# Attention in three layers rebuilt around pairs of heads: row maxima, bias and operand layout

### Which function is being tuned?

```python
# layer 0: causal, relative bias that is constant from 128 positions on
att = jnp.einsum('bhtd,bhsd->bhts', q, k) / np.sqrt(D) + bias[None]
att = jnp.where(causal[None, None], -jnp.inf, att)
out = jnp.einsum('bhts,bhsd->bhtd', jax.nn.softmax(att, axis=-1), v)
# layer 1: causal, scores from outer products of two low-rank factors, 4 x 8 = 32 terms per head
# layer 3: all keys, no bias
scores = jnp.einsum('bhqd,bhkd->bhqk', q, k) / jnp.sqrt(HD)
ctx = jnp.einsum('bhqk,bhkd->bhqd', jax.nn.softmax(scores, axis=-1), v)
```

### Which lines change?

- Layers 0 and 3: two heads lie in one operand tile, on partitions 0 to 63 and 64 to 127, and the two heads' products of the first pass follow each other, each from its half of the contraction rows. The operands of layer 1 keep their 96 rows.
- First pass: two pairs of banks; one unit fills a bank for each of two heads, and one VectorE reduction takes the maxima of both. Bias (layer 0, one bf16 part) and mask (layer 1) are now added by TensorE matmuls of their own before the reduction.
- Maxima: two bf16 parts in place of three, turned by VectorE's 32 x 32 transpose, and sent by 8 small DMAs a group (4 in layer 1); TensorE's transposes and ScalarE's copy go. Constant rows of -1 in the key operand, written by GpSimd, replace the selector rows.
- Bias: split into bf16 parts as a line and laid out by DMA from memory; the reversal is done by the matmul that adds it. The flips, copies and splits during the first mixture go.
- One bank (in place of two) for all other products; some copies move from ScalarE to GpSimd or from VectorE to ScalarE; the first operands of a layer are written and read earlier.

```diff
-    def flip(self, pe, banks):
-        pe.wait_ge(self.tiled, 32)
-        for k in range(HEADS // 2):
-            for way in range(2):
-                if k >= 2:
-                    pe.wait_ge(self.copied if way else self.split_done, k - 1)
-                self.g.nc.tensor.matmul(banks[way][k % 2][:], self.g.flip[:],
-                                        self.tiles[:, way, 2 * k:2 * k + 2, :].rearrange("p h c -> p (h c)"),
-                                        start=True, stop=True).then_inc(self.flipped[way], 1)
...
+        lines = self.g.bias_lines.tensor
+        for n in range(PARTS):
+            act.dma_start(self.kq[:, :, n, :], bass.AP(lines, n * HEADS * self.L + 1, [[1, P], [self.L, HEADS], [1, 2 * P]])
+                          ).then_inc(self.tiled, 16)
+        act.dma_start(self.qk[:], bass.AP(lines, self.BACK * HEADS * self.L, [[1, P], [self.L, HEADS], [1, 2 * P]])
+                      ).then_inc(self.tiled, 16)
...
+    row_units = [[3], [2, 0], [1]] if causal else [[0], [1], [2], [3]]
...
+            q_op, k_op = sb("queries", [P, RING, PAIRS, T], BF16), sb("keys", [P, RING, PAIRS, T], BF16)
+            op_loads, max_loads = 4, 8
...
+        rows_bank = lambda k: 2 * (k % 2)
+        cols_bank = 4
+        o_bank, misc_bank = g.bank[6], g.bank[7]
...
-                        sp.dma_start(op[0:TERMS * HD, i, :, :],
-                                     g.terms[b % 2][side].rearrange("j (d h) t -> (j d) h t", h=HEADS)[:, GH * q:GH * (q + 1), :]
-                                     ).then_inc(op_loaded[i], 16)
-                    sp.dma_start(q_op[MAX_AT:MAX_AT + MAX_ROWS, i, :, :], zeros[MAX_AT:MAX_AT + MAX_ROWS, None, :]
-                                 .to_broadcast([MAX_ROWS, GH, T])).then_inc(op_loaded[i], 16)
+                        sp.wait_ge(first_written, 16 * 6)
+                    else:
+                        sp.wait_ge(written, 16 * 6 * (b + 1))
+                    for r in range(2):
+                        for side, op in enumerate((q_op, k_op)):
+                            stored = g.terms[b % 2][side][:, GROUP_ROWS * q:GROUP_ROWS * (q + 1), :].rearrange(
+                                "j (d p r) t -> r j d p t", d=HD, p=PAIRS)
+                            sp.dma_start(op[HALF * r:HALF * r + MAX_AT, i, :, :], stored[r]).then_inc(op_loaded[i], 16)
...
             def load_maxima(G):
-                sp.wait_ge(max_cols, G + 1)
-                dst = q_op[MAX_AT:MAX_AT + MAX_ROWS, G % RING, :, :] if split else \
-                    q_op[MAX_AT1:MAX_AT1 + MAX_ROWS, G % RING, 1, :, :]
-                sp.dma_start(dst, max_t[:, None, :].to_broadcast([MAX_ROWS, GH, T])).then_inc(max_loaded, 16)
+                sp.wait_ge(max_turned, G + 1)
+                i = G % RING
+                for quarter in range(4):
+                    queries = lambda rows: rows.rearrange("k p (t a c) -> k p t a c", t=GROUP, a=4)[:, :, :, quarter, :]
+                    if split:
+                        for r in range(2):
+                            at = 32 * quarter + GH * r
+                            sp.dma_start(queries(q_op[HALF * r + MAX_AT:HALF * r + K_ROWS, i, :, :]),
+                                         max_t[at:at + GH, G % 2, :]).then_inc(max_loaded[G % 2], 16)
+                    else:
+                        at = 32 * quarter
+                        sp.dma_start(queries(q_op[MAX_AT1:K_ROWS1, i, 1, :, :]),
+                                     max_t[at:at + MAX_PARTS * GH, G % 2, :]).then_inc(max_loaded[G % 2], 16)
...
+            def rows_unit(G, p, u):
+                i, k = G % RING, G * X + p * U + u
+                if k >= 2:
+                    pe.wait_ge(rows_taken, k - 1)
+                c0 = 0
+                for t in row_units[u]:
+                    query, w = slice(t * P, (t + 1) * P), keys_seen[t]
+                    for r in range(2):
+                        dst = g.psum[:, rows_bank(k) + r, c0:c0 + w]
+                        if split:
+                            half = slice(HALF * r, HALF * r + MAX_AT)
+                            mm = nc.tensor.matmul(dst, q_op[half, i, p, query], k_op[half, i, p, 0:w],
+                                                  start=c0 == 0, stop=kind == 3, skip_group_check=True)
+                        else:
+                            j = 2 * p + r
+                            nc.tensor.matmul(dst, q_op[0:3 * KR, i, 0, j, query], k_op[0:3 * KR, i, 0, j, 0:w],
+                                             start=c0 == 0, stop=False, skip_group_check=True)
+                    c0 += w
+                if kind == 3:
+                    mm.then_inc(rows_psum, 1)
+            def rows_bias(G, p, u):
+                k, c0 = G * X + p * U + u, 0
+                for t in row_units[u]:
+                    w = keys_seen[t]
+                    near = min(2 * P, w) if kind == 0 else P
+                    for r in range(2):
+                        dst = g.psum[:, rows_bank(k) + r, c0 + w - near:c0 + w]
+                        if kind == 0:
+                            h = GH * (G % GROUPS) + 2 * p + r
+                            mm = nc.tensor.matmul(dst, g.flipb[:], bias_qk[:, h, 2 * P - near:2 * P], start=False, stop=True, skip_group_check=True)
+                        else:
+                            mm = nc.tensor.matmul(dst, g.identb[:], g.mask_qk[:], start=False, stop=True, skip_group_check=True)
+                    c0 += w
+                mm.then_inc(rows_psum, 1)
+            def columns_unit(G, p, u, r):
+                i, k, j = G % RING, 2 * (G * X + p * U + u) + r, 2 * p + r
+                if k >= 2:
+                    pe.wait_ge(probs_ready, k - 1)
                 c0 = 0
                 for s in units[u]:
-                    dst = bank[:, c0:c0 + width[s]]
-                    q0 = first_query[s]
-                    key = slice(s * P, (s + 1) * P)
+                    dst = g.psum[:, cols_bank + r, c0:c0 + width[s]]
+                    key, query = slice(s * P, (s + 1) * P), slice(first_query[s], T)
                     if split:
-                        mm = nc.tensor.matmul(dst, k_op[0:K_ROWS, i, j, key], q_op[0:K_ROWS, i, j, q0:T],
-                                              start=True, stop=kind == 3)
+                        half = slice(HALF * r, HALF * r + K_ROWS)
+                        mm = nc.tensor.matmul(dst, k_op[half, i, p, key], q_op[half, i, p, query],
+                                              start=c0 == 0, stop=kind == 3, skip_group_check=True)
                     else:
-                        nc.tensor.matmul(dst, k_op[0:3 * KR, i, 0, j, key], q_op[0:3 * KR, i, 0, j, q0:T],
-                                         start=True, stop=False)
-                        nc.tensor.matmul(dst, k_op[0:MAX_AT1 + MAX_ROWS, i, 1, j, key],
-                                         q_op[0:MAX_AT1 + MAX_ROWS, i, 1, j, q0:T], start=False, stop=False)
-                        mm = nc.tensor.matmul(bank[:, c0:c0 + P], g.identb[:], g.mask_kq[:], start=False, stop=True)
+                        nc.tensor.matmul(dst, k_op[0:3 * KR, i, 0, j, key], q_op[0:3 * KR, i, 0, j, query],
+                                         start=c0 == 0, stop=False, skip_group_check=True)
+                        nc.tensor.matmul(dst, k_op[0:K_ROWS1, i, 1, j, key], q_op[0:K_ROWS1, i, 1, j, query],
+                                         start=False, stop=False, skip_group_check=True)
+                    c0 += width[s]
+                if kind == 3:
+                    mm.then_inc(cols_psum, 1)
+            def columns_bias(G, p, u, r):
+                c0 = 0
+                for s in units[u]:
                     if kind == 0:
-                        w = min(2 * P, width[s])
-                        for p in range(3):
-                            mm = nc.tensor.matmul(bank[:, c0:c0 + w], g.identb[:], bias_kq[:, h, p, 0:w],
-                                                  start=False, stop=p == 2)
+                        w, h = min(2 * P, width[s]), GH * (G % GROUPS) + 2 * p + r
+                        for n in range(PARTS):
+                            mm = nc.tensor.matmul(g.psum[:, cols_bank + r, c0:c0 + w], g.flipb[:], bias_kq[:, h, n, 0:w],
+                                                  start=False, stop=n == PARTS - 1, skip_group_check=True)
+                    else:
+                        mm = nc.tensor.matmul(g.psum[:, cols_bank + r, c0:c0 + P], g.identb[:], g.mask_kq[:],
+                                              start=False, stop=True, skip_group_check=True)
                     c0 += width[s]
                 mm.then_inc(cols_psum, 1)
...
+                for x in range(X):
+                    p, u = divmod(x, U)
+                    if R:
+                        rows_unit(n + 2, p, u)
+                    if C:
+                        if x == 0:
+                            pe.wait_ge(max_loaded[n % 2], 16 * max_loads * (n // 2 + 1))
```

(119 more changed lines are left out.)

754 lines of the change are left out of this document (368 added, 386 removed).

### What did one profiled run look like?

How to read it: one execution, slowest core, us unless ns; L and a number is a source line. 1 busy time by engine, 2 the same in 40 slices (tenths; PEclk the granted TensorE clock), 3 DMA queues, 4 the chain that set the end, 5 groups by cost and what they waited for, 6 DMA issues and landing times. The chain is left out here.

```text
span 1750.5 us, 23588 instructions
## 1 busy us (share of the span) xinstructions
PE 1276.2 (73%) x7882; PEld 726.2 (41%) x7890; DVE 965.6 (55%) x3384; ACT 662.0 (38%) x1306; POOL 429.8 (25%) x479
## 2 busy tenths in 40 slices
PE   2854999995667858999978775824915988887294
PEld 2542555663455524555544534423601222322163
DVE  4226777762024559787725496940066877774102
ACT  1521554552222135666542132301401665665041
POOL 5232101003230035444000031343521011011533
PEclk9985999997797967999989886856955899999597
DMA  9224421202520036555309000022324221210233
GB/s 237 81 83 95 98 75 37 66 21 56 165 81 32 1 97 191 171 163 158 108 6 139 1 7 1 1 73 62 112 57 102 61 71 33 61 31 8 86 111 107
DMA packets 135071, 137.47 MB, mean 79 GB/s; under 512 B 13487, under 2 KB 115475, under 8 KB 134960
## 3 DMA queue, kind: packets, MB, share of 16 engines
q1 hardware_dynamic: 119456, 114.44, 25.9%
q0 software_dynamic: 6656, 11.88, 2.1%
q10 hardware_dynamic: 8848, 9.76, 2.1%
HBM read 82.91 MB, written 48.39 MB: 75 GB/s over the span
## 5 line engine op out<-in xcount | busy, mean ns | idle before, releaser
L1827 ACT ACTIVATE att_probs<-bank 128x512 f32<-128x512 f32 (+1 forms) x640 | 335.9, 556 | 232.8 <-PE bank L1666 92.0
L1678 PE MATMUL bank<-att_keys,att_queries 96*128 96x512 bf16 (+3 forms) x512 | 179.3, 364 | 40.3 <-DMA att_queries<-att_zeros 26.2
L101 POOL TENSOR_TENSOR rstd<-var_eps,neg_half 128x4 f32<-128x4 f32 x52 | 53.3, 1025 | 591.5 <-DVE var_eps L92 591.5
L1933 DVE TENSOR_REDUCE att_maxima<-bank 128x1 f32<-128x512 f32 x256 | 162.3, 685 | 51.8 <-PE bank L1678 51.2
L1655 PE MATMUL bank<-att_queries,att_keys 96*128 96x512 bf16 (+3 forms) x512 | 176.2, 348 | 8.5 <-ACT att_probs L1827 6.2
L1693 PE MATMUL bank<-att_probs,att_values 128*32 128x512 f32 (+3 forms) x1536 | 165.9, 507 | 4.0 <-ACT att_context_t L1834 3.2
L747 POOL DMA_INDIRECT returned<-moe_out,moe_slot_tokens x112 | 108.0, 964 | 194.4 <-DVE moe_out L709 170.0
L136 PE MATMUL bank<-ident,normalised_rows 128*128 128x128 f32 x192 | 44.9, 378 | 144.5 <-DVE normalised_rows L110 128.7
L1935 DVE CUSTOM_DVE_ANT_0 bank<-bank,mask_qk 128x128 f32<-128x128 f32 (+3 forms) x256 | 121.5, 512 | 40.9 <-PE bank L1681 40.2
L646 ACT ACTIVATE moe_hidden<-bank,moe_b 128x320 f32<-128x320 f32 (+1 forms) x128 | 78.0, 609 | 132.4 <-PE bank L588 131.2
L595 PE MATMUL bank<-moe_w,moe_hidden 128*128 128x128 f32 (+1 forms) x896 | 110.5, 279 | 12.9 <-ACT moe_hidden L646 8.3
(11 more groups left out here) (248 smaller groups left out, 2362.5 us busy)
## 6 DMA issues: line engine op xcount, KB each, us to landing
score_terms<-att_parts SPq DMA_DIRECT2D x48, 384.0 KB, 3.1
moe_w<-l_w SPq DMA_DIRECT2D x64, 256.0 KB
moe_back<-returned SPq DMA_DIRECT2D x24, 256.0 KB, 4.3
att_queries<-score_terms SPq DMA_DIRECT2D x32, 192.0 KB
att_keys<-score_terms SPq DMA_DIRECT2D x32, 192.0 KB
att_queries<-score_terms SPq DMA_DIRECT2D x16, 384.0 KB, 4.3
att_keys<-score_terms SPq DMA_DIRECT2D x16, 384.0 KB, 5.6
dispatched<-untaken SPq DMA_DIRECT2D x2, 2064.0 KB, 28.0
```

What stands on the lines that cost most here:

```text
L1678: mm = nc.tensor.matmul(dst, q_op[0:K_ROWS, i, j, query], k_op[0:K_ROWS, i, j, 0:keys_seen[t]], start=True, stop=True)
L1827: nc.scalar.activation(probs[:, G % 2, j, at:at + w], cols_bank[k % CB][:, 0:w], ACT.Exp).then_inc(probs_ready, 1)
L1933: ins = nc.vector.tensor_reduce(best, bank[:], axis=AX, op=ALU.max)
```

### How long did it take before?

| | |
|---|---|
| time, median of 3 | 1741.5 us (1738.73 to 1744.66) |
| profiled execution: time, span | 1752.25 us, 1750.5 us |
| mean granted clock of TensorE | 0.86 of full speed |
| PE busy | 1276.2 us, 73% of the span, x7882 |
| PEld (weight loads) busy | 726.2 us, 41% |
| DVE (VectorE) busy | 965.6 us, 55% |
| ACT (ScalarE) busy | 662.0 us, 38% |
| POOL (GpSimd) busy | 429.8 us, 25% |
| first to last start of a row maximum, layer 0 (L1941) | 159.1 to 383.3 us |
| the same, layer 1 (L1935) | 655.9 to 875.1 us |
| the same, layer 3 (L1933) | 1336.6 to 1578.4 us |

### What happened to the run time?

Run time went down by 2.3%.

The changed kernel takes 1701.3 us (median of 4 runs, 1693.4 to 1709.5) against 1743.1 us for the kernel before beside it (1738.7 to 1747.1): a ratio of 0.9765, with a 95% interval of 0.9736 to 0.9793, or 41.8 us faster. The two profiled executions lie further apart, 1750.5 and 1699.1 us of span, so a stage table from them sums to 51.4 us: the profiled one of the kernel before took 1752.25 us, 9 us more than the median, and any of its stages can hold a part of that. "Row products" are the first pass, with queries on the partitions; a row or context product is dated by the start of its weight load.

The account below looks back on a forecast made before the run. TensorE was taken to set the pace in layers 0 and 1, with no engine full in layer 3. Terms of -42, -5, +12, -10 and -8 us sum to -53 from 1741.5: 1688 us, range 1630 to 1735.

Parts of the forecast that it names:

- Layer 3: Layer 3 attention: joint reduction and overlapping half-array products cut a pair from 2.03 to 1.7 us, -42 us.
- Layer 0: Layer 0 attention: bias products cost up to 42 us; halved passes, dropped transposes and fewer waits offset them, -5 us net.
- Layer 1: Layer 1 attention: 256 mask products on TensorE add 28 us, less dropped transposes and waits, +12 us net.
- Around the stages: Outside the attention stretches: work leaving the first mixture and the layers' starts, -18 us together.
- The flips': First mixture: flips, copies and splits leave it, about -10 us.
- The starts: Starts of the layers: zero fills and selectors are dropped, -8 us.
- The rival: Attention: halves don't overlap, one shared bank stalls TensorE; layer 3 gains only 10 us, about 1764 us; slower 0.09.

### Why was the prediction right, and where its terms were not?

The forecast was 1688 us, 1630 to 1735, and faster; the kernel took 1701.3 us (1743.1 before). Direction and range held; the forecast gain of 53 us came out at 42. That the total came so near is in part luck: layer 3 gave 15 us less than its term and layer 1 came out 15 us better than its own.

**The main cause.** Of the 42 us, 18 are the two heads' products running at once on the two halves of the array: with both made to use the whole array, and so to follow each other 0.22 us apart, the kernel took 1719.8 us. Another 14 are the flips of the bias tiles, which stood in TensorE's stream ahead of the first mixture: with them and their copies put back the kernel took 1715.3 us, and that mixture's first combination came 11.7 us later.

By stage, more than half of the 51 us between the two profiled executions lies in layer 3, whose first to last row product went from 241.7 to 214.3 us, and to 208.5 in three other kernels that leave its code as it is and in which TensorE's clock rose almost as early as in the kernel before. Without the overlap it took 221.4 us, 7 us more than the changed kernel and 13 more than those three. With the first pass on three banks in place of four, each handed over by itself, it took 224.8 us against 215.0. These 10 us are not to be added to the overlap's, since with three banks only 63 of 128 pairs of row products started together, against 124. The old route of the maxima, over TensorE and ScalarE, gave 214.0 us where the clock rose as early as in the three kernels with 208.5, so some 5 us. Two reductions in place of the joint one cost 0.7 us, and the new order alone in the kernel before gave 3.1. Of the 33 us at a like clock at least 5 are put down to no part by any run, and more as far as banks and overlap are the same thing; that stays open.

**Layer 3: right mechanism, term too large (-42 us forecast, -27 measured).** The step was a pace of 2.03 us a pair before and 1.7 after, times 128 pairs. Over the whole layer it was 1.89 us before (241.7 over 128) and 1.67 after (214.3). So the pace after was forecast well, and the pace before was the mis-sized number: 2.03 was read in one window of 120 us, while the layer's first three groups of heads, in which the second pass has not begun or just begins, took 1.59 us a pair. The forecast's reason was also too simple. It priced the joint reduction by its length (1205 ns worked out, 1215 measured, against 1370 for two). Two reductions overlap when they follow each other, and the joint one spares VectorE only 60 ns a pair; undoing it moved the layer by 0.7 us. TensorE's ordered stream stops for both other engines: in 110 us of layer 3 its weight loads waited 25.5 us for VectorE's banks and 21.6 us for ScalarE's.

**Layer 0: -5 us forecast, +0.5 measured, by balance.** That its new bias products would be paid by halves and fewer waits held. They cost 23.6 us (left out, the layer took 200.6 us, not 224.2), against up to 42 us in the forecast. The overlap gives back only 8.2 us there. The forecast had no term for what halves bring with them: each change between products on half the rows and products on all of them costs TensorE's stream some 0.1 us (a bias product starts 0.21 us after a 50-row product of 256 columns, and 0.11 us after a 114-row one), and the layer has 215 such changes, an estimated 20 us where TensorE is busy 98.7 us of 100. The other 15 us that were given back must come from what else left TensorE's stream and from fewer waits (it was busy 92.8 us in the same window before), which is worked out and not tested.

**Layer 1: +12 us forecast, -3 measured. This is the step that failed.** The forecast charged 256 mask products to TensorE at 110 ns, because TensorE was 95 us busy of 100, and counted VectorE's relief as a few us. The products took about what was charged (117 ns each, 15.7 us of 120), and yet the layer did not become longer: 215.8 us, and 216.0 to 217.8 in seven other kernels with the same code, against 219.1 before and 218.7 in another kernel with the old code. With the mask put on VectorE, as an instruction of its own, the layer took 216.5 us. There VectorE was busy 94 us of 100 and TensorE 94, so moving the mask between them changed nothing. A TensorE that reads 95% busy still had its stream stopped by VectorE (its weight loads waited 18.1 us of 120 for VectorE's banks before). What the mask cost in its old form, inside VectorE's reduction, is not shown.

**Around the stages: -18 us forecast.** The flips' -10 us came (-9.7; 11.7 when they were put back). The starts were forecast at -8 us, and that is not shown. From the last addition to the rows before layer 1 to its first row product it took 40.4 us before and 34.7 in the changed kernel, but in eight other kernels with the same code it took 35.3 to 35.9 us three times and 39.6 to 40.7 us five times, so the 5.7 us came in some executions and not in others. The other starts took 2 us more. The 4 us between layers 1 and 3 are mostly spread as well: the kernel before with only the order in layer 3 changed took 429.1 us there, against 432.5 for the kernel before and 428.3 for the changed one.

**The rival** was that the halves would not overlap and one shared bank would stall TensorE. They do overlap. No stall of size on the shared bank shows: in 110 us of layer 3 TensorE's products outside the two passes waited 1.8 us in all at the most in any one line.

### What carries over to other kernels?

- An engine that reads 95% busy is not proof that a product costs its full length in time: where three engines hand banks round, take one part out on the chip before pricing it. Here a mask cost the layer the same as products of TensorE and as an instruction of VectorE.
- Products on half of the array's rows save time only between products like them. Each change to full height and back costs some 0.1 us here, so it pays to group the half-height products, above all where TensorE is full. The grouping itself was not tried.
- Side work that stands in an ordered stream ahead of a stage's first work is paid in full (12 us here).
- An experiment that undoes an overlap must keep all else about the instructions the same, and one that takes a buffer away must be looked at for what else went with it: look at the start-to-start times before trusting its total.
- Compare a stage only with executions in which the clock took the same course. By the kernel after, the old route of the maxima seemed free in layer 3; by kernels with a like clock it cost 5 us.

### What did the runs show of the hardware?

- Products of 512 columns on 48 or 50 rows, one on each half of the array, ran as a pair in 0.39 us, and pairs started 0.22 to 0.23 us apart, as single 96-row or 112-row products do.
- Alternating heights (48 and 112 rows) stretched that to 0.32 us a product, and the kernel that did so was over 80 us slower than the changed one, where taking the overlap away at one height cost 18 us.
- The same 0.1 us falls between half-height and full-height products of different kinds: 0.21 us from a 50-row product of 256 columns to the next on 128 rows, 0.11 us from one on 114 rows.
- Two VectorE reductions of 512 elements, 679 ns long each, started 598 ns apart when nothing held the second.
- At the start of layer 3 the granted clock stayed at 0.50 (1.2 GHz) through the first 30 us in the changed kernel, with TensorE busy 21 us of them, and was 0.68 on average over the next 30; the stretch of one and the same code took 208.5 to 214.3 us with it. In the kernel before, with TensorE busy 24 us in the first 30, those averages were 0.61 and 0.93.
